# Attention of a fused adaLN block, with every tile projected two tiles ahead

**Profiler page.** How to read it: one execution, slowest core, us unless ns; L and a number is a source line. 1 busy time by engine, 2 the same in 40 slices (tenths; PEclk the granted TensorE clock), 3 DMA queues, 4 the chain that set the end, 5 groups by cost and what they waited for, 6 DMA issues and landing times.

```text
span 659.9 us, 15388 instructions
## 1 busy us (share of the span) xinstructions
PE 518.1 (79%) x3971; PEld 364.2 (55%) x3972; DVE 469.4 (71%) x1609; ACT 296.0 (45%) x843; POOL 379.7 (58%) x558
## 2 busy tenths in 40 slices
PE   4485969899889889889879989871259999999900
PEld 3142535455456446446546546441159999999900
DVE  7748758787977976976987977824526666666638
ACT  1142436465555555464456454412126565655600
POOL 1212336565686586586587585566715666666645
PEclk9596979999998998997998998965559999999965
DMA  9000160000010010000000010000222222222166
GB/s 302 15 9 8 40 265 15 12 9 18 14 33 22 9 33 27 10 30 22 17 30 27 13 34 25 13 27 10 70 58 68 61 65 68 68 59 68 55 186 197
DMA packets 40732, 34.81 MB, mean 53 GB/s; under 512 B 6381, under 2 KB 37584, under 8 KB 40288
## 3 DMA queue, kind: packets, MB, share of 16 engines
q1 hardware_dynamic: 31696, 23.10, 12.3%
q0 software_dynamic: 4320, 8.47, 3.7%
q10 hardware_dynamic: 4656, 2.53, 1.3%
HBM read 18.72 MB, written 11.61 MB: 46 GB/s over the span
## 4 chain that ended last, share of the span: by engine, by line
POOL 30%; issue 26%; DVE 23%; PE 15%; DMA 3%; ACT 1%; SPq 1%; POOLq 1%; DVEq 0%; ACTq 0%
POOL expert_out L713 10%; POOL expert_in L649 6%; PE S L1221 3%; POOL nrs L610 3%; DVE Pm L873 3%; PE O L1237 2%; DVE nst L950 2%; PE O L1240 2%; POOL seen_p L712 2%; DMA kp<-k 2%; DVE qw L867 2%; POOL gg L666 2%; POOL np L625 1%; POOL y_all L638 1%; POOL k L598 1%
## 5 line engine op out<-in xcount | busy, mean ns | idle before, releaser
L564 ACT ACTIVATE Pm<-S,smallt 128x128 f32<-128x128 f32 x284 | 81.0, 368 | 77.1 <-PE S L1366 77.1
L713 POOL DMA_INDIRECT expert_out<-kp,state x71 | 72.9, 1026 | 36.2 <-issue 36.2
L873 DVE TENSOR_TENSOR Pm<-S,cst 128x512 f32<-128x512 f32 x128 | 82.2, 683 | 13.0 <-PE S L1221 11.0
L1221 PE MATMUL S<-qeo,kT 32*128 32x256 f32 x512 | 78.5, 424 | 0.0
L1366 PE MATMUL S<-zT_all 128*128 128x128 f32 x568 | 77.3, 280 | 0.0
L1366 PEld LDWEIGHTS S<-zT_all 128*128 128x128 f32 x568 | 70.7, 196 | 0.5
L610 POOL TENSOR_TENSOR nrs<-nve,half 128x4 f32<-128x4 f32 (+3 forms) x35 | 31.9, 910 | 61.5 <-DVE nve L957 61.2
L649 POOL DMA_INDIRECT expert_in<-work,desti x56 | 56.0, 1001 | 14.6 <-issue 13.6
L1105 DVE COPY zT_all<-w1T 128x512 f32 x71 | 30.4, 428 | 41.0 <-PE S L1366 26.3
L1240 PE MATMUL O<-Pm,vs 128*17 128x128 f32 x1024 | 57.4, 299 | 0.0
L1221 PEld LDWEIGHTS S<-qeo,kT 32*128 32x128 f32 x512 | 48.1, 196 | 14.9 <-issue 7.4
(11 more groups left out here) (224 smaller groups left out, 1216.7 us busy)
## 6 DMA issues: line engine op xcount, KB each, us to landing
state<-expert_in SPq DMA_DIRECT2D x71, 65.0 KB
kp<-k SPq DMA_DIRECT2D x32, 112.0 KB, 2.1
x_all<-in_x_dram SPq DMA_DIRECT2D x8, 256.0 KB, 6.5
w1T<-in_W1T_dram SPq DMA_DIRECT2D x1, 2048.0 KB, 8.8
w2T<-in_W2T_dram SPq DMA_DIRECT2D x1, 2048.0 KB, 14.1
y_all<-expert_out SPq DMA_DIRECT2D x8, 256.0 KB, 4.9
w1T<-expert_out SPq DMA_DIRECT2D x8, 256.0 KB, 5.4
out_dram<-x_all ACTq DMA_DIRECT2D x8, 256.0 KB, 2.6
```

The costliest lines, as they stand in the source:

```text
L564: act.activation(hT[:, u % 2, k, :], S[u % 2][:, k * P:(k + 1) * P], ACT.Gelu, bias=smallt[:, bass.ds(e * 4 + k + SM_B1, 1)]).then_inc(s[" ...
L713: pool.indirect_dma_start(Y, bass.IndirectOffsetOnAxis(ap=xt[:, u, D + 1:D + 2].bitcast(I32), axis=0), ys[:, u, :], None, bounds_check=2 * ...
L873: dve.tensor_tensor(Pm[:, 4 * j:4 * j + 4, :], S[j % 2][:, :].rearrange("p (h i) -> p h i", i=P), mask, ALU.mult).then_inc(s["pm"], 1)
L1221: ins = pe.matmul(S[j % 2][:, half_ * 256:(half_ + 1) * 256], kT[r:r + 32, half_, :], qeo[r:r + 32, b % 2, half_, :, :], start=True, stop= ...
```

**Starting point.**

| what | value |
|---|---|
| median of 3 runs | 659.53 us (655.45 to 659.94) |
| the profiled execution, its own time | 661.79 us |
| its span | 659.9 us |
| busy: PE / DVE / ACT / POOL | 518.1 / 469.4 / 296.0 / 379.7 us |
| chain that ended last, by engine | POOL 30%, issue 26%, DVE 23%, PE 15%, DMA 3% |
| mask multiplications (L873), 128 of them | 683 ns each |
| scores (L1221), 512 of them | 78.5 us busy |
| indirect sends (L649), 56 of them | 1001 ns each |

**Reference program.**

```python
# x: 4 batches x 1024 rows x 128; 16 heads of 16; 8 experts, 2 chosen for each row; all float32
h = layernorm(x) * (1 + ca) + sa                      # sa, ca, ga, ... from silu(c) @ wmod
v, p = split(ln(h) @ W_in); q = ln(h) @ Wq + bq; k = ln(h) @ Wk + bk
q = softmax(q, over the 16 of a head); k = softmax(k, same)
k = (1 - smear) * k + smear * (k of the row before)
q, k = q / s, k / s
attn = tril((q @ k.T) * mask)                         # mask: a decay per head, or ones
o = attn @ v / (attn.sum(-1) + eps)
x = x + ga * ln((silu(p) * o) @ W_out)
h = layernorm(x) * (1 + cb) + sb
top 2 of h @ Wg.T per row, weights by softmax
x = x + gb * sum over the 2 of weight * (gelu(h @ W1[e].T + b1[e]) @ W2[e].T + b2[e])
```

**Change tried.** Each engine's step is put in a new order. Tile n+2 is projected (queries and keys) in step n directly behind the second pair of scores, and its values and gate at the step's end; its exponential, sums and scaled keys are also made in step n, so everything up to the scaled keys is a tile deeper. VectorE begins a step with the masks and turns to the division of tile n-1 after the first two; the state's update is made a step later, and in the last chunk, where no later chunk reads it, not at all. The transposed keys of tile n+1 are made at the end of step n, in the free half of bank `TD` instead of `TA`. ScalarE copies the values of tile n+1 out of PSUM in step n, thus a step after their projection, and takes the exponential late in the step. The rows for the experts have two buffers, used in turn, with a semaphore each (`c_sc0`, `c_sc1`), where before one buffer served all chunks but the last; GpSimd's sends are spread over three steps (3, 3, 2) instead of two. Removed lines of the steps are left out below; they are in the kernel above.

```diff
...
         def z_there(n):

             return not isinstance(n, int) or 4 * AHEAD <= n + 6 < NT
+
+        def carried(n):
+
+            return min(n, NT - B)
...
-            def front(n, b):
+            def exponential(n):
                 until(act, s["d"], n + 1)
                 until(act, s["tq"], n)
-                until(act, s["k2"], n)
+                until(act, s["k1"], n)
                 until(act, s["sum"], n)
                 act.activation(ex[:, :], qk[:, :], ACT.Exp).then_inc(s["e"], 1)
+
+            def values(n, b):
                 until(act, s["pvp"], n + 1)
-                until(act, s["u"], n - 1)
...
+
+            def keys(n):
+                until(act, s["tk"], n + 1)
+                until(act, s["sc"], 4 * n)
+                act.copy(kT[:, :, :], TD[:, 2 * P:].rearrange("p (i t) -> p i t", i=2)).then_inc(s["kt"], 1)
+
+            def outputs_T(n):
+                until(act, s["o"], n + 1)
+                until(act, s["g"], n)
+                act.copy(oT[:, :, :], O[:, :]).then_inc(s["oc"], 1)
...
-            def step(c, b, first=False, last=False):
+            def step(c, b):
                 n = c * 4 + b
                 nxt = (b + 1) % B
...
+                if n + 1 < NT:
+                    values(n + 1, nxt)
+                if n > 0:
                     normalise(n - 1)
-                if not last:
-                    front(n + 1, nxt)
-                if not last:
+                if n + 1 < NT:
                     queries(n + 1, nxt)
...
                     until(act, s["tg"], n)
...
                     act.copy(gT[:, :, :], TA[:, 0:2 * P]).then_inc(s["gt"], 1)
...
+                if n + 2 < NT:
+                    exponential(n + 2)
...
+                if n + 1 < NT:
+                    keys(n + 1)
+                if n > 0:
...
-                act.copy(oT[:, :, :], O[:, :]).then_inc(s["oc"], 1)

             first_z(0)
-            front(0, 0)
+            exponential(0)
+            values(0, 0)
             for c in range(1, AHEAD):
...
+            for c in range(NC):
                 for b in range(B):
...
+                    step(c, b)
+            outputs_T(NT - 1)
...
-            def front(n, b):
+            def keys(n):
                 until(pool, s["rk"], n + 1)
...
                 pool.tensor_tensor(heads(k1[:, :]), heads(ex[:, DE:]), bcast(rk[:, 0, :], DH),
                                    ALU.mult).then_inc(s["k1"], 1)
+
+            def silu(n, b):
                 until(pool, s["ep1"], n + 1)
...
-                at, choice, b = last_chunk(g), i // B, i % B
+                at, choice, b = g % 2, i // B, i % B
...
-            SENDS = {(3, 0): (0,), (3, 1): (1, 2, 3), (0, 0): (4,), (0, 1): (5, 6, 7)}
-
...
+            SENDS = {3: (0, 1, 2), 0: (3, 4, 5), 1: (6, 7)}
+
+            def sends(c, b):
+                turn = c - 1 if b < 2 else c
                 if routed(turn):
-                    for i in SENDS.get((b, place), ()):
+                    for i in SENDS.get(b, ()):
                         send(turn - BEHIND, i)
...
-            def step(c, b, first=False, last=False):
+            def step(c, b):
...
+                if n > 0:
+                    norm_power(n - 1)
+                if c < NC - 1:
+                    until(pool, s["kf"], n + 1)
+                    until(pool, s["u"], n)
+                    pool.tensor_tensor(heads(kw[:, :]), heads(kf[:, b % 2, 0:P]), bcast(cst[:, C_WK:C_WK + HD], DH),
...
+                if n > 0:
                     gate(n - 1, (b - 1) % B)
                     affine_products(n - 1, (b - 1) % B)
-                if not last:
-                    front(n + 1, (b + 1) % B)
-                if not first:
+                if n + 1 < NT:
+                    silu(n + 1, (b + 1) % B)
+                if n > 0:
                     affine_sums(n - 1, (b - 1) % B)
-                sends(c, b, 1)
-                norm_power(n)
...
+                sends(c, b)
+                if n + 2 < NT:
+                    keys(n + 2)
...
+            keys(0)
+            silu(0, 0)
+            keys(1)
+            for c in range(NC):
                 for b in range(B):
-                    step(c, b, first=c == 0 and b == 0)
...
+                    step(c, b)
+            norm_power(NT - 1)
             gate(NT - 1, 3)
-            sends(NC, 0, 1)
+            sends(NC, 0)
+            sends(NC, 1)
...
+            def query_sums(n, b):
+                until(dve, s["sum"], n + 1)
                 until(dve, s["dn"], 2 * (n - 1))
                 dve.tensor_tensor(epsq[:, b % 2, :], deps[:, :], sm[:, b % 2, 0:H], ALU.mult).then_inc(s["eq"], 1)
...
-                until(dve, s["u"], n - 1)
+                until(dve, s["u"], carried(n - 1))
+                until(dve, s["tk"], n - 1)
                 dve.tensor_tensor(kf[:, b % 2, :], k1[:, :], kp[:, b, :], ALU.add).then_inc(s["kf"], 1)
...
-            def step(c, b, first=False, last=False):
-                n = c * 4 + b
...
+            def carry(n, b):
                 until(dve, s["s1"], n + 1)
                 until(dve, s["o"], n + 1)
                 for half_ in range(2):
                     own = state[:, b, 8 * half_:8 * half_ + 8, 0:VW]
                     dve.scalar_tensor_tensor(own, own, cst[:, C_LAM + half_:C_LAM + half_ + 1],
                                              own_kv[:, 8 * half_:8 * half_ + 8, :], ALU.mult, ALU.add).then_inc(s["st"], 1)
+
+            def products(n):
+                until(dve, s["u"], n + 1)
+                until(dve, s["st"], 2 * n)
+                dve.tensor_tensor(own_kv[:, :, :], M[:, 0:2 * HV].rearrange("p (h w) -> p h w", w=VW),
+                                  cst[:, C_BM:C_BM + 2 * HV].rearrange("p (h w) -> p h w", w=VW),
+                                  ALU.mult).then_inc(s["s1"], 1)
+
+            def step(c, b):
+                n = c * 4 + b
+                nxt = (b + 1) % B
+                masked(n, 0)
+                masked(n, 1)
+                if n > 0:
+                    back(n - 1, (b - 1) % B)
+                if n + 1 < NT:
+                    query_sums(n + 1, nxt)
+                masked(n, 2)
+                masked(n, 3)
+                if n + 2 < NT:
+                    front1(n + 2, (b + 2) % B)
+                if n + 1 < NT:
+                    queries(n + 1, nxt)
+                    front3(n + 1, nxt)
+                if 0 < n <= NT - B:
+                    carry(n - 1, (b - 1) % B)
+                if c < NC - 1:
+                    products(n)
+                if n + 2 < NT:
+                    front2(n + 2, (b + 2) % B)
                 if b == 0 and routed(c):
                     take_logits(c - BEHIND)
+                if b == 2 and routed(c):
+                    take_places(c - BEHIND)
+                statistics(n)
+                if b == 1 and routed(c):
+                    choose(c - BEHIND)
+                if b == 2 and routed(c):
+                    settle(c - BEHIND)

             def gates():

@@ -990,14 +1020,13 @@

             def settle(g):

-                rows = rows_at[last_chunk(g)]
+                rows = rows_at[g % 2]

                 until(dve, s["c_e2"], g + 1)
                 dve.tensor_scalar_add(e3[:, :], e2[:, :], 1.0).then_inc(s["c_w"], 1)
...
             queries(0, 0)
+            front1(1, 1)
             front3(0, 0)
+            front2(1, 1)
...
             def g_back(n):
                 until(pe, s["oc"], n + 1)
-                until(pe, s["s1"], n + 1)
+                until(pe, s["s1"], carried(n + 1))
...
                 until(pe, s["gg"], n + 1)
-                until(pe, s["kt"], n + 2)
                 until(pe, s["yc"], n)
...
-            def step(c, b, first=False, last=False):
-                n = c * 4 + b
-                nxt = (b + 1) % B
+            def keys(n, b):
                 until(pe, s["kf"], n + 1)
...
+                until(pe, s["qT"], n + 1)
+                until(pe, s["kt"], n)
                 for i in range(2):
...
+                    ins = pe.transpose(TD[:, (2 + i) * P:(3 + i) * P], kf[:, b % 2, i * P:(i + 1) * P], ident)
                 ins.then_inc(s["tk"], 1)
...
+
+            def products(n, b):
                 until(pe, s["kw"], n + 1)
...
                 ins.then_inc(s["u"], 1)
+
+            def step(c, b):
+                n = c * 4 + b
+                nxt = (b + 1) % B
+                until(pe, s["qt"], n * 2 + 2)
+                until(pe, s["kt"], n + 1)
+                scores(n, b, 0)
+                scores(n, b, 1)
+                if n > 0:
+                    g_back(n - 1)
+                if n + 1 < NT:
+                    queries(n + 1)
+                scores(n, b, 2)
+                scores(n, b, 3)
+                if n + 2 < NT:
+                    until(pe, s["n_za"], n + 3 - 4 * AHEAD)
+                    front_qk(n + 2, (b + 2) % B)
+                values(n, b, 0)
+                if n > 0:
+                    t_gate(n - 1)
```

(96 more changed lines are left out.)

64 lines of the change are left out of this document (11 added, 53 removed).

**Outcome.** New time over old: 0.987, so faster.

The changed kernel takes 648.2 us (median of 4 runs, 646.1 to 653.15), beside 658.09 us of the kernel before in the same series. The ratio is 0.987, with an interval of 0.9824 to 0.9916. The profiled execution took 646.87 us, with a span of 645.0 us.

The account below looks back on a forecast made before the run. The prediction took the round of one attention tile as the bound: 12.6 to 11.3 us over 31 steps gives 40 us, less 8 us of costs, so 32 us and a time of 627 us, range 609 to 650 us.

Parts of the forecast that it names:

- the sum: Over the whole kernel: 40 us gained less 8 us of costs, so 32 us, giving 627 us.
- the round of one attention tile: Attention steps: one tile's step takes 12.6 us, no engine is full, and the rest is engines waiting for one another.
- three waits: Attention steps: TensorE for the exponential (34.7 us), VectorE for shifted keys (26.9 us) and state products (19.2 us), all removed.
- The size of the new round: Attention steps: fuller engine's work, 10.7 us, about 11.3 us with clock 0.94 and routing; 31 steps give 40 us.
- The stall at the weight loads: VectorE's waits for shifted keys, 26.9 us, once 7.2 us: taken out, the keys having about half a step more to land.
- Start and tail: Before the first step a second tile's projection and sums, about 4 us; behind the last tile five GpSimd sends, about 3 us.
- The other side: GpSimd's three-send step delays the powers; TensorE loses 2 us net in three of four steps; 668 us; slower by over 1%: 0.06.

**Why the gain was a third of the forecast.**

**What the measured outcome is made of.** The change makes the kernel 1.3% faster (658.1 to 648.2 us). About half of that, 5 us, comes from its smallest part: the state's products and update are no longer made in the last chunk. With them put back the kernel took 653.5 us, 0.5% less than the kernel before (interval 0.2% to 0.9%), and the last four steps 46.7 us instead of 40.7. All the rest together is therefore worth about 3 us. It is that little mainly because the steps with routing did not follow: VectorE's choice of the experts, 2.0 us in one piece, now stands directly ahead of the masks that TensorE waits for, and the two steps around it became longer (136.9 to 144.6 us over the six chunks with routing). With part of the choice made a step earlier the kernel took 635.7 us. That 648.2 us lies inside the stated range (609 to 650 us) is luck: it is owed to the omitted update, which had no price in the sum, and without which the time is 653.5 us.

**What bounds the kernel, and which waits go (right).** The prediction took the round of one attention tile as the bound and named three waits that the change takes out of it. TensorE's wait for the exponential is gone (the 34.7 us named for it are the wait of the weight loads; the matmuls themselves waited 15.0 us). VectorE's wait for the state's products fell from 19.2 to 4.4 us between 90 and 430 us, and its wait for shifted keys from 26.9 to 7.0 us. The steps of tiles 5 to 7, which have no routing, took 10.0 to 10.6 us, where they had taken 10.6 to 12.1, and in the first two of them TensorE was busy without a gap.

**The size of the new round (the step that failed).** The prediction put the new round at 11.3 us for every step, from TensorE's busy time and the clock, and multiplied 1.3 us by 31 steps to 40 us. The profile shows 11.9 us, 22.8 us over the 31 steps, and 6 us of those are the omitted update. One average for all steps is what failed. Against 1.3 us a step, in us:

| steps | forecast | measured |
|---|---|---|
| the first 4 | 5.2 | -0.5 |
| the next 7 | 9.1 | 2.5 |
| the 16 middle ones, all with routing | 20.8 | 10.2 |
| the last 4 | 5.2 | 10.6 |

The old average of 12.6 us held a first step of 22.4 us and a fourth of 17.0 us, with the start and a stall in them that the change does not remove. What one round for all steps left out:

- *Routing comes in pieces, not as an average.* Of the four steps of a chunk, the second and third, between which VectorE makes its choice, became longer: 144.6 us over the six chunks with routing, where they had taken 136.9. The first and fourth fell from 160.8 to 132.7 us. TensorE, which now has little else to do between its pairs of scores, idles 2.1 us there. With 1.2 us of the choice moved a step earlier the pair fell to 133.2 us, and the kernel to 635.7 us, a ratio of 0.968 instead of 0.987 to the kernel before. Not all of that is the choice: the profile of that kernel was 7.0 us ahead before the edit acts, and 4.0 us of the pair's 11.4 stand in the last chunk, which two edits elsewhere shortened by 2.9 and 4.1 us; at the same mean clock some 8 us remain. It is not ScalarE's work behind the choice: with that taken a step later the kernel stayed at 649.1 us, and the same 2.2 us of idle time stood before the scores.
- *GpSimd's sends held the first step of a chunk.* In the kernel before that step took 15.8 us in the middle chunks (14.5 to 17.1), and its chain ran through three sends in a row before it came to the exponential that TensorE waits for:

```profile
186.55 1.04 POOL expert_in L649
...
187.89 0.96 POOL expert_in L649
...
189.16 0.95 POOL expert_in L649
...
190.13 1.06 POOL nrs L610
...
191.91 1.25 ACT nt L477 x3
193.16 0.53 ACT ex L449
...
193.73 0.44 PE TD L1211 x2
```

  After the change it took 12.1 to 13.6 us. The exponential is made a tile earlier there, so this chain is cut, but the sends are also spread over three steps instead of two (GpSimd was busy for 10.6 us of the first such step instead of 13.9). No run has one without the other, so their shares in the gain of these steps are not shown.
- *VectorE's instructions became longer.* In the 16 middle steps VectorE's idle time fell by 17.3 us and its busy time rose by 7.1 us with the same instructions. The sum of the scaled and shifted keys (`kf`) took 675 ns on average instead of 431. One of them, beside the GpSimd instruction that it overlapped, in the changed kernel:

```profile
210.36 1.06 POOL L654 TENSOR_TENSOR y_all<-np,move 128x384 f32<-128x384 f32 x1
210.47 1.24 DVE L870 TENSOR_TENSOR kf<-k,kp 128x256 f32<-128x256 f32 x1
```

  and one of the kernel before:

```profile
316.01 0.43 DVE L849 TENSOR_TENSOR kf<-k,kp 128x256 f32<-128x256 f32 x1
```

  GpSimd's instruction ends at 211.42 us and VectorE's 0.29 us behind it; alone it takes 0.43. The Trainium skill, page "SBUF — State Buffer", section "Who interferes with whom", says that a VectorE instruction with two inputs in SBUF contends with a GpSimd instruction that reads SBUF. The trace agrees for these: `kf` has two such inputs and was stretched, and the masks, whose scores lie in PSUM, took 683 ns before and 681 after. With the maximum of each tile left out, 0.69 us of VectorE's work in every step, the same 16 steps took 190.1 us instead of 189.4, and some 11 us less work lowered its busy time by 2.1 us only, since other instructions grew. VectorE's busy time is thus no measure of how full it is. That the growth costs time is argued, not shown: TensorE was busy for 177 of these 190 us and may hold the steps by itself.
- *The clock.* In the 16 middle steps it was 0.94, as the prediction had assumed, and 0.93 before: there it explains nothing of the miss. The first eleven steps lost by it: 0.77 from the copy of tile 0 to that of tile 4, where it was 0.83 before, and 0.96 instead of 1.00 in the next seven. It fell to 1.2 GHz for 7 us after TensorE's idle time behind the choice (once 1.57 and 0.57 us idle, then 0.53 of full speed from 218.5 to 225.5 us), and in five of the six chunks with routing the third step's mean was below 1.00. What that costs shows in the third step of a chunk in the kernel with the choice split: 15.8 us at a mean of 0.67, and 10.2 us at 1.00 two chunks later. It also differs from run to run: three kernels with the same instructions up to tile 8 reached it at 155.5, 153.0 and 148.5 us. In a pair with the weight loads moved, the 16 middle steps took 193.1 us in the old order at a clock of 0.97, and 193.4 us in the new order at 0.91.

**The stall at the weight loads (counted as removable; it is not).** The prediction counted all 26.9 us of waits for shifted keys as removed. The longest, 7 us, is the transfer for tile 4, which stands in the queue behind the loads of the experts' weights, and a tile of lead can't change that: its issue came 4.3 us earlier (81.9 instead of 86.2 us), and VectorE could use the keys of tile 4 at 94.8 us before and at 95.7 us after. With the loads moved behind the last shift the changed kernel fell from a ratio of 0.987 to 0.9745, and the old order with the same edit from 1 to 0.9884. So both lose some 7 to 8 us there, and the stall is no part of the difference between them.

**Start and tail.** The start was forecast at 4 us and measured 6.4; ten of its microseconds went by at half clock, which they had not before, and in three of four other profiles of the same instructions it was 3.5 to 4.6 us. The tail was forecast at 3 us and measured 1.4. The two prices make 7 us, and the sum takes off 8. The last step took 7.2 us instead of 14.2 and more than gave the start back: 3.4 us of that are the omitted update (with it the step took 10.6 us), the rest is work of the last tiles that had been done ahead. The prediction's sum has no term for either.

**The other side.** The danger named was that GpSimd's step with three sends delays the powers, for 668 us. It did not come: the powers' wait for VectorE fell (from 51.3 to 9.8 us between 90 and 430 us), and no wait of TensorE for GpSimd stands in the 16 middle steps.

**What stays open.** The shares of choice, contention and clock in the 17 us that the 31 steps fell short by are not separated: fewer idle gaps of TensorE change the clock, and a profile is one execution. The spread sends were not tried alone, nor was the deeper projection. What a kernel of the new order would take without contention was not tried.

**What to carry to other kernels.**

Going one tile deeper removes waits only up to the work of the fullest engine in each step, so size the new round from the steps with the extra work (here routing), chunk by chunk, and look at what stands directly ahead of the instruction that the bound engine waits for. A lead of one tile does nothing for a stall that is fixed in time by a queue. When a change has several parts, price the small ones too: here the omitted update gave about half of the gain.

**What the runs showed of the hardware.**

- A VectorE addition with two SBUF inputs took 0.43 us alone and up to 1.24 us beside GpSimd. Taking 11 us of other work from VectorE made such instructions longer (675 to 874 ns on average), and the steps did not become shorter (190.1 us for 16, after 189.4).
- TensorE's clock fell to half for about 7 us several times in the attention stage, in which the engine was busy for 176.6 of 189.4 us; once after idle times of 1.57 and 0.57 us. The third step of a chunk took 15.8 us at a mean of 0.67 and 10.2 us at 1.00 in one and the same profile.
- The old order ran the same 16 steps in 199.6 us at a mean of 0.93 and, with the weight loads moved away from other steps, in 193.1 us at 0.97. Kernels with the same instructions up to tile 8 reached it 7.0 us apart. A difference of a few microseconds between two profiles can be clock alone.
